# Scaling the rotary tables inside the attention loop instead of once ahead of it, through DRAM

**Profile.** The page is one execution under the profiler, slowest core; times in us unless marked ns, Lnnn a source line. Parts: engine busy times, 40 slices in busy tenths (PEclk is TensorE's granted clock), DMA queues, the critical chain, the costliest instruction groups (busy, mean ns, idle before and its releaser), DMA issues.

```text
span 1649.3 us, 46686 instructions
## 1 busy us (share of the span) xinstructions
PE 1451.6 (88%) x19015; PEld 1143.2 (69%) x19015; DVE 1270.4 (77%) x1688; ACT 1289.0 (78%) x1952; POOL 1115.5 (68%) x682
## 2 busy tenths in 40 slices
PE   5998986789999999999996576889999999999986
PEld 3776864677777777777774453767777777777764
DVE  6776665878888888888865865878888888888863
ACT  4876866688888888888875845678888888888874
POOL 3323113778888888888862544778888888888860
PEclk8999998999999999999998877999999999999998
DMA  4312002765665557565540002666565656566542
GB/s 113 100 43 92 13 7 51 132 122 114 117 126 116 118 121 125 118 111 122 114 83 7 1 9 66 127 118 118 124 113 117 116 119 124 114 118 122 114 76 58
DMA packets 359522, 157.50 MB, mean 95 GB/s; under 512 B 299330, under 2 KB 335244, under 8 KB 359308
## 3 DMA queue, kind: packets, MB, share of 16 engines
q1 hardware_dynamic: 359308, 154.50, 47.1%
HBM read 27.29 MB, written 6.29 MB: 20 GB/s over the span
## 4 chain that ended last, share of the span: by engine, by line
PE 36%; ACT 23%; DVE 14%; POOL 9%; issue 9%; DMA 6%; SPq 1%; DVEq 0%; POOLq 0%; ACTq 0%
PE PS L197 6%; DMA t<-t 5%; PE PS L199 5%; PE PS L198 5%; POOL t L1235 4%; POOL t L1241 3%; DVE t L1093 3%; ACT t L899 3%; ACT t L912 2%; ACT t L933 2%; PE PS L742 2%; ACT t L985 2%; PE PS L761 2%; PE PS L717 2%; DVE t L1122 2%
## 5 line engine op out<-in xcount | busy, mean ns | idle before, releaser
L1235 POOL TENSOR_TENSOR t<-t 128x1024 f32<-128x1024 f32 x128 | 440.0, 3438 | 166.8 <-DVE t L1093 146.0
L1241 POOL TENSOR_TENSOR t<-t 128x512 f32<-128x512 f32 x256 | 320.8, 1275 | 18.9 <-POOL t L1235 0.9
L1087 DVE TENSOR_REDUCE t<-t 128x16 f32<-128x1024 f32 x128 | 156.1, 1220 | 110.6 <-ACT t L899 110.6
L197 PE MATMUL PS<-wqh,HH 128*128 128x512 f32 x384 | 173.4, 452 | 50.3 <-DVE t L1093 26.1
L899 ACT ACTIVATE t<-PS 128x1024 f32<-128x1024 f32 x128 | 131.5, 1027 | 78.3 <-PE PS L199 78.1
L1093 DVE SCALAR_TENSOR_TENSOR t<-t,PS 128x1024 f32<-128x1024 f32 x128 | 155.2, 1213 | 21.4 <-ACT t L906 21.4
L1122 DVE TENSOR_REDUCE t<-PS 128x8 bf16<-128x1024 f32 x128 | 156.0, 1219 | 16.8 <-PE PS L691 16.8
L742 PE MATMUL PS<-t 128*64 128x65 f32 x4096 | 147.5, 224 | 24.1 <-DVE t L1153 22.4
L912 ACT CAST t<-t 128x1024 bf16<-128x1024 f32 x128 | 133.2, 1041 | 38.9 <-POOL t L1241 36.9
L1103 DVE TENSOR_TENSOR t<-t 128x1024 f32<-128x1024 f32 x128 | 156.9, 1226 | 4.4
L1110 DVE TENSOR_TENSOR t<-t,PS 128x1024 bf16<-128x1024 f32 x128 | 155.5, 1215 | 5.1 <-ACT PS L919 5.1
(11 more groups left out here) (250 smaller groups left out, 3632.8 us busy)
## 6 DMA issues: line engine op xcount, KB each, us to landing
t<-t SPq DMA_DIRECT2D x254, 130.0 KB, 2.5
t<-turns SPq DMA_DIRECT2D x128, 128.0 KB, 2.7
t<-yT SPq DMA_DIRECT2D x112, 128.0 KB
t<-t SPq DMA_TRANSPOSE x304, 3.2
t<-in_c_rope SPq DMA_DIRECT2D x32, 128.0 KB, 2.2
turns<-t SPq DMA_DIRECT2D x32, 128.0 KB, 2.0
t<-in_L_attn_a_x SPq DMA_DIRECT2D x4, 512.0 KB, 6.8
out_x<-t SPq DMA_DIRECT2D x8, 256.0 KB, 3.6
```

Of the source, the lines that this page charges most:

```text
L197: e.matmul(o, ah, bh, start=not more, stop=False, skip_group_check=True)
L1235: e.e.tensor_tensor(BL.tc.rearrange("p (x h) d -> p x h d", x=2), BL.qn.rearrange("p (x h) d -> p x h d", x=2), sin.to_broadcast([128, 2, ...
L1241: e.e.tensor_tensor(tv[:, :, 32 * s:32 * s + 32], tv[:, :, 32 * s:32 * s + 32], BL.tc[:, :, 32 * (1 - s):32 * (1 - s) + 32], ALU.add).then ...
```

**Timings so far.**

- time, median of 3 runs (lowest, highest): 1647.89 us (1645.48 to 1651.17)
- the profiled execution: its time, its span: 1651.17 us, 1649.3 us
- granted TensorE clock, mean of the execution: 0.962
- busy: TensorE, VectorE, ScalarE, GpSimd: 1451.6, 1270.4, 1289.0, 1115.5 us
- GpSimd busy from 1040 to 1600 us (second transformer): 467.26 of 560 us
- GpSimd busy from 700 to 760 us (first transformer, second layer): 52.33 of 60 us
- shares of the chain that ended last: TensorE, ScalarE, VectorE, GpSimd, DMA: 36%, 23%, 14%, 9%, 6%

**Task.**

```python
def _layer(x, wqkv, qs, ksc, wo, lg, lb, w1, b1, w2, b2):
    h = shift_token(x)
    q, k, v = jnp.split(h @ wqkv, 3, axis=-1)
    q, k, v = (to_heads(q), to_heads(k), to_heads(v))   # 8 heads of 64
    q = l2norm(q) * qs          # qs, ksc: one factor for each of the 64 columns, per layer
    k = l2norm(k) * ksc
    q, k = rotary_xpos(q, k)    # q * cos * scale + rotate_half(q) * sin * scale
    o = local_attention(q, k, v)            # windows of 64, each sees the one before
    x = x + o.transpose(0, 2, 1, 3).reshape(b, n, INNER) @ wo
    ...                                     # layernorm, w1, gelu gate, w2, residual
```

**Modification.** The tensor `turns`, the two buffers and the three semaphores of the scaling ahead are gone, and with them all 32 loads, scalings and stores of stage 2. In the transformer stages the tables are loaded straight from the input, and GpSimd multiplies each loaded table in place by the layer's factors: the table of tile 0 before the stage begins, that of tile s+1 in step s, just behind the rotary work of tile s-1. Both rotary products now wait for the scaling (`tb_sc`) instead of the load (`tb_ld`).

```diff
-        turns = nc.dram_tensor("turns", (128, 2, 4 * DH * NT), F32, kind="Internal").ap()
...
         def self_attention_sp(e, stage):
             others_ended(e, stage)
-            def load_turn(p):
-                e.wait_ge(S.tr_st, 16 * (p - 2 + 1))
-                e.wait_ge(S.tr_ld, 16 * p)
-                t = p % NT
-                e.e.dma_start(BR.tb[p % 2], a["c_rope"][:, 4 * DH * t:4 * DH * (t + 1)]).then_inc(S.tr_ld, 16)
-            def store_turn(p):
-                l, t = divmod(p, NT)
-                e.wait_ge(S.tr_sc, p + 1)
-                e.wait_ge(S.tr_st, 16 * p)
-                e.e.dma_start(turns[:, l, 4 * DH * t:4 * DH * (t + 1)], BR.tb[p % 2]).then_inc(S.tr_st, 16)
-            def layer_turns(l):
-                for p in range(NT * l, NT * l + NT):
-                    load_turn(p)
-                    if p > NT * l:
-                        store_turn(p - 1)
-                store_turn(NT * l + NT - 1)
...
-                if l == 0:
-                    layer_turns(0)
...
-            layer_turns(1)
-            e.wait_ge(S.tr_st, 16 * 2 * NT)
...
         def self_attention_pool(e, stage):
             others_ended(e, stage)
-            def scale_turns(l):
-                for p in range(NT * l, NT * l + NT):
-                    tb = BR.tb[p % 2].rearrange("p (c x) -> p c x", c=2)
-                    e.wait_ge(S.tr_ld, 16 * (p + 1))
-                    e.e.tensor_tensor(tb, tb, qks[:, l, :, :].rearrange("p a b -> p (a b)")[:, None, :]
-                                      .to_broadcast([128, 2, 2 * DH]), ALU.mult).then_inc(S.tr_sc, 1)
-            e.wait_ge(S.ld_small, 16 * (len(small) + 2))
-            scale_turns(0)
...
-            scale_turns(1)
...
             def tables(i):
-                l, t = tile(i)[0], i % NT
+                t = i % NT
                 if i >= 4:
                     e.wait_ge(S.la_rp, 2 * hi(i - 4) + 2)
                 e.wait_ge(S.tb_ld, 16 * hi(i))
-                e.e.dma_start(BL.tb[i % 4], turns[:, l, 4 * DH * t:4 * DH * (t + 1)]).then_inc(S.tb_ld, 16)
+                e.e.dma_start(BL.tb[i % 4], a["c_rope"][:, 4 * DH * t:4 * DH * (t + 1)]).then_inc(S.tb_ld, 16)
...
             def rope(i):          # VectorE
                 e.wait_ge(S.la_qn, hi(i) + 1)
                 e.wait_ge(S.la_lo, hi(i - 1))
-                e.wait_ge(S.tb_ld, 16 * (hi(i) + 1))
+                e.wait_ge(S.tb_sc, hi(i) + 1)
...
         def layers_pool(e, stage, u):
+            def scale_tables(i):
+                l = tile(i)[0]
+                tb = BL.tb[i % 4].rearrange("p (c x) -> p c x", c=2)
+                e.wait_ge(S.tb_ld, 16 * (hi(i) + 1))
+                e.e.tensor_tensor(tb, tb, qks[:, l, :, :].rearrange("p a b -> p (a b)")[:, None, :]
+                                  .to_broadcast([128, 2, 2 * DH]), ALU.mult).then_inc(S.tb_sc, 1)
             def rope(i):
                 g = hi(i)
                 e.wait_ge(S.la_qn, g + 1)
-                e.wait_ge(S.tb_ld, 16 * (g + 1))
+                e.wait_ge(S.tb_sc, g + 1)
...
+            scale_tables(0)
             low_for_attention(0)
             others_ended(e, stage)
             for s in range(STEPS):
                 if chunk_at(s, 11) is not None:
                     low_normed(chunk_at(s, 11))
                 if 0 <= s - 1 < TS:
                     rope(s - 1)
+                if s + 1 < TS:
+                    scale_tables(s + 1)
```

More of the change, by code:

```diff
@@ L63, in build @@
             "w_hi w_lo w_g w_2h w_2l w_c w_1h w_1l w_bm w_bb "
-            "tb_ld tr_ld tr_sc tr_st ys_l sl_hi sl_lo ys_f sf_hi sf_lo "
+            "tb_ld tb_sc ys_l sl_hi sl_lo ys_f sf_hi sf_lo "
             "la_pj la_sq la_ss la_rn la_qn la_ta la_tc la_rp la_hi la_hp la_lo la_ht la_lt la_mx la_mr "
@@ L146, in build @@
                 with ExitStack() as sc:
-                    BR = Names(w1=arena(sc, [2, 2 * HID]), w1g=arena(sc, [2, 2 * HID]),
-                               tb=[arena(sc, [4 * DH]) for _ in range(2)])
+                    BR = Names(w1=arena(sc, [2, 2 * HID]), w1g=arena(sc, [2, 2 * HID]))
                 with ExitStack() as sc:
```

**Forecast.** The prediction took no engine alone as the limit in the tile loop, with GpSimd part of the loop. Nothing saved in self-attention and 21 us added in the loop gave 1648 + 21 = 1669 us, range 1650 to 1698.

**Effect.** New time over old: 1.0051, so slower.

The changed kernel takes 1656.61 us (median of 5 runs, 1654.36 to 1657.45) against 1646.86 us (1645.48 to 1651.17) before: 9.75 us more, ratio 1.0051 with a 95% interval of 1.0035 to 1.0066. It is slower, by a little under half of the 21 us that were forecast.

A forecast was written before the change was run, and what follows sets the result against it.

The forecast's parts named there:

- Scalings mostly in idle time: Tile loop: 95 us more GpSimd work, whose 3.0 us per four tiles meet 4.5 us of unevenly placed waits.
- The slip of 0.75 us in each of 32 periods of four tiles, 24 us, taken as 21: Tile loop: the larger slip on the path once every four tiles, 24 us, less a few absorbed by other engines.
- The third sine product and ScalarE behind it as the carrier: Tile loop: third sine product, without any wait before it, comes 0.75 us late; ScalarE's high copy waits for GpSimd's products and additions.
- Nothing saved in the self-attention stage: Self-attention stage: taking out 32 scalings and 64 transfers saves nothing, as no engine waited for the scalings.
- No slowdown at all, given 0.16: Tile loop: waits hold the scalings, slips lie in the shadow of TensorE and ScalarE; time stays 1648 us; chance 0.16.

**Why the prediction got the direction and missed the size.**

**What made the kernel slower.** The 128 scalings on GpSimd inside the tile loop cost about 11 us, give or take some 4: with all of them left out, and with them the factors of queries and keys, the kernel took 1644.89 us (ratio to before 0.9986) instead of 1656.61 us (1.0051). Most of that, about 9 us, comes from one scaling in four, the one that stands ahead of the low half of the normed rows, which TensorE multiplies next: with it alone left out the kernel took 1646.72 us (ratio 0.9998, 0.9984 to 1.0012), while leaving out another quarter, the one ahead of GpSimd's longest idle time, changed nothing (1656.09 us, ratio 1.0053). In the traces of these two, the stretches from the twelfth sine product of a stage to its last differ by 7.3 us. Against the 11 us stand 2 to 3 us saved in the self-attention stage.

**Scalings mostly in idle time: right.** The prediction set 95 us of new GpSimd work against 4.5 us of idle time in four steps, and said that the idle time is uneven and that the place ahead of the third sine product has none. With the fourth scaling, the one in that place, left out, the other three cost no more than some 2 us (ratio 0.9998 against 0.9986 with none), which is inside the intervals.

**The slip of 0.75 us in each of 32 periods of four tiles, 24 us, taken as 21: this step failed, by a factor of two.** It measured about 11 us.
- A period that nothing else holds up grew by 0.55 us (36.61 to 37.15 us), not by 0.75 us. Counted from the first sine product of such a period, the third came at 18.15 us before (1147.74 to 1165.89 us) and at 18.53 us after (1264.21 to 1282.74 us): 0.38 us late and not 0.75. The fourth came at 26.53 us and at 27.09 us: 0.56 us late and not 0.44. The long wait ahead of the next first product did not swallow that slip, as the prediction had it do; it went into the period.
- The prediction put the slip on all periods alike. Of the 26 periods with the full feed-forward part (13 in each stage), 11 were longer than 36.8 us before already, up to 38.7 us, and there the slip is partly hidden: from the twelfth sine product of a stage to its last, the mean period grew only from 37.05 to 37.34 us and from 37.20 to 37.45 us, by 0.29 and 0.25 us, 7 us in all.
- The first two periods of a stage run without the full feed-forward part. In the second stage they took 29.8 and 34.3 us before and 30.1 and 33.3 us after: no loss. In the first stage the second one took 4.1 us longer, at a lower granted clock; whether the change brings that about is not shown. With it the two loops grew by 11.1 us in the traces, without it by 7.0 us.

**The third sine product and ScalarE behind it as the carrier: wrong in the first place.** ScalarE's wait for the additions stayed the same (15.8 and 16.3 us, from 1040 to 1580 us). The first reader that was held up is TensorE, whose matmul waited already 0.3 us for the low half before and up to 0.9 us after. The low half started 7.42 us after the second sine product before and 7.99 us after, later by 0.57 us, and the period grew by as much:

```profile
1282.83 0.49 PE L195 MATMUL PS<-HH,w1h 128*114 128x512 f32 x1 [0.63 <-POOL HL L1222]
```

But that wait is not a cause that could be cured by itself. With the scaling moved behind the low half the wait was 0.3 us again, yet ScalarE waited 5 us more and the kernel took 1657.49 us; with it moved behind the third sine product as well, TensorE waited for the next low half instead, and the kernel took 1654.59 us. Every operation in this stretch of GpSimd's order has a reader that waits for it. How much of the small differences between these two runs and the changed kernel is real is not settled: the undisturbed period fell from 37.15 to 37.0 and 36.8 us, the times did not follow it clearly. With the scaling furthest back, the first two periods of the second stage took 33.1 and 34.3 us instead of 30.1 and 33.3 us.

**Nothing saved in the self-attention stage: wrong, by 2 to 3 us.** That no engine waited for the scalings was read rightly, but it was not the question. In that stage a scaling that met a subtraction of VectorE lengthened it (1.23 to 1.75 us) or was lengthened (0.74 to 1.81 us), and a small addition of VectorE beside a scaling took 0.70 us instead of 0.15 us. Without the 32 multiplications, all transfers kept, the kernel took 1643.31 us (ratio 0.9980, 0.9964 to 0.9997) and the stage's last subtraction started at 227.6 instead of 230.5 us. That the multiplications cost this time is shown by this run; that it is these lengthened operations that carry it is read from the trace, where nine such additions before became two. The Trainium skill, SBUF - State Buffer, "SBUF: two separate sides", describes the interface that GpSimd shares with VectorE as an exclusive lock, which a VectorE operation with two SBUF inputs takes too, against a GpSimd operation that reads SBUF. Two pairs in the trace of the kernel before agree with that to within 0.15 us: the second of each ends 0.6 us (a scaling, 0.74 us alone) and 1.1 us (a subtraction, 1.23 us alone) after the first.

**No slowdown at all, given 0.16: did not happen.** The interval of the ratio lies above 1.003.

**What to carry to other kernels.**

Work added to an engine with idle time costs what it delays the next reader by, so look at what stands right behind the insertion and who waits for it, place by place: here one place cost about 9 of 11 us and another nothing, for the same 0.73 us. In a software pipeline do not multiply the slip by all periods; the periods already held up by something else hide part of it. And work off the critical path can still be paid for by a neighbour: when two engines lengthen each other, look at the maximum duration beside the median, not only at who waited for whom.

**What the runs showed of the hardware that was not expected.**

The timeline of the kernel before shows GpSimd's sine product and VectorE's cos product side by side:

```profile
1277.76 1.23 DVE L1103 TENSOR_TENSOR t<-t 128x1024 f32<-128x1024 f32 x1
1277.81 3.45 POOL L1235 TENSOR_TENSOR t<-t 128x1024 f32<-128x1024 f32 x1 [0.15 <-DVE t L1093]
```

The sine product (3.44 us as a rule) took 2.40 us in the run with twice the scaling when VectorE's cos product had run before it and not beside it, so about 1.0 us of its usual time goes to standing beside that operation of 1.23 us. That it waits for it is my reading; no run took the cos product away. The other way round, the cos product took 1.53 us at 1282.32 us in the changed kernel, where GpSimd's low half still ran. It took over 1.3 us 21 times of 128, 1.98 us at most, and never before the change: a mean of 1281 instead of 1226 ns. Such lengthening is likely a part of why a second set of scalings of 93 us cost 77 us, while the first cost 11, though no run takes it apart: once the low half slipped behind the cos product, it took 2.27 instead of 1.28 us.
